# A gated graph convolution on eight cores: distances from one rounded product, gate biases written by ScalarE, another order of loads and first steps

## The chip, the cores and the metric

The kernel runs on the eight cores of one Trainium2 chip, each with its own TensorE (PE), VectorE (DVE), ScalarE (ACT), GpSimd (POOL) and a DMA queue that SyncE (SP) fills. The cores work on their own batches and send each other nothing. The metric is the device time in microseconds of the slowest core, median of several executions.

## What is computed

The input x is 32 batches of 256 nodes with 128 features, adj a 0/1 matrix of 256x256 for each batch. Four blocks follow each other, each on the layer-normed result of the one before and added to it: a gated graph convolution, 30 steps of a small feed-forward recurrence, graph attention, and a mixture of heads. Only the first is touched:

```python
xc = jnp.transpose(x, (0, 2, 1))
h = _bn(_conv1d(xc, conv1_w, 0), bn1_g, bn1_b, bn1_m, bn1_v)
h = jax.nn.relu(h)
h = _bn(_conv1d(h, conv2_w, 8), bn2_g, bn2_b, bn2_m, bn2_v)      # 17 taps
x_conv = jnp.transpose(jax.nn.relu(h + xc), (0, 2, 1))
s = x @ w_se.T + b_se                                             # 3 columns
sq = jnp.sum(s * s, axis=-1)
dist = sq[:, :, None] + sq[:, None, :] - 2.0 * jnp.einsum('bnd,bmd->bnm', s, s)
A = jnp.exp(-dist) * mask                                         # mask is adj
msg = jax.nn.relu(x @ w_msg.T + b_msg)
x_nmp = jnp.einsum('bnm,bmd->bnd', A, msg)
x_in = jnp.concatenate([x_conv, x_nmp], axis=-1)
gi = x_in @ w_ih.T + b_ih
gh = x @ w_hh.T + b_hh
...
r = jax.nn.sigmoid(gi_r + gh_r)
z = jax.nn.sigmoid(gi_z + gh_z)
nn_ = jnp.tanh(gi_n + r * gh_n)
return (1.0 - z) * nn_ + z * x
```

## The kernel before

Each core takes B = 8 batches through the stage `gated_conv`, four of them its own (four more serve as heads of later blocks), one after the other. A batch is two tiles of 128 nodes. Every engine has one list of instructions, written out by hand in the functions `sync`, `gpsimd`, `scalar`, `vector` and `tensor`; semaphores join them. There is no scheduler: what stands first in an engine's list is issued first, and what waits holds all behind it.

On TensorE, turn n (n = 0 to 8) brings in batch n and finishes batch n-1. Its order is: `turn` (transposes of the normed x into p_xT), `turn_adj` (transposes of adj), the first 8 of 17 taps of the convolution of batch n-1 (`convolve`), `bring_in` (the 3-column product for s and the first convolution, both into p_h1), `messages`, the other 9 taps, `distances` of batch n, and `gates` of batch n-1 (first the product A x msg into p_nmp, then the gates). Most products are made of three matmuls of rounded halves (`product`: upper x upper, upper x rest, rest x upper; type F32R, one pass each); `cut` on VectorE makes the halves. The product for the distances and A x msg are plain float32, which runs in passes.

The distance product uses 35 rows: s in rows 0 to 2 and s squared in rows 32 to 34 (`dist_r`, from ScalarE), against s and the constant -0.5 (`dist_l`, copied by VectorE). A second, one-column product with `negatives` gives minus the squared norm of each node into p_nmp, which ScalarE copies (`nsq`) and uses as the bias of two exponentials, one for each tile. The biases of gates and messages are added in PSUM by matmuls of three-row bf16 parts (`bias3`) with ones; the parts are split on VectorE (`biases`) and moved by three DMAs.

The start: SP's queue loads x of batch 0, all of w_first (conv1, messages, recurrent gate weights), x of batch 1, adj 0, both halves of the conv weights, w_ih, adj 1, x of batches 2 to 7, and then waits for the bias parts. The weights of later stages wait for GpSimd's zero fills (`zeroed`), and adj 2 and later stand behind them. GpSimd does, in this order: constants, the root for batch 0 (a power of -0.5), zeroes, roots for batches 1 to 3, `build_constants` (zero fills and tables for later stages), and only then for each batch a root, `difference` (x minus candidate), `update` (adding to x) and the next norm's root. VectorE's `step(n)` closes batch n-2 (`close`, `closed`) ahead of its own `bring_in(n)`.

In turn 5 VectorE also makes weights for the next stage (`next_weights`). The next stage's work begins in the lists during the last turn.

## Time and profile before

| | us |
|---|---|
| median of 3 executions | 638.49 (637.67 to 639.01) |
| the profiled execution's own time | 638.18 |
| span of its slowest core (core 1), first to last instruction | 636.3 |
| the other cores' spans | 631.9 to 635.3 |
| convolution stage, about | the first 160 |
| TensorE busy | 594.3 (93%) |
| VectorE, ScalarE, GpSimd busy | 469.7, 379.2, 355.9 |

A page of the profile has the busy time of each engine, the span in 40 slices, the chain of work that ended last, and the costliest groups. Busy time over the whole span says little here: the stages have different limits, so windows and the timelines of single engines are read instead. In a timeline a row is: start in us from the span's start, duration in us, engine, line, operation, out<-in, shapes, count; in brackets the idle time before it and who ended it. Matmuls overlap (a row of 0.28 us may be followed 0.12 later), so the distance of starts counts, not the duration.

### The profile page before, as it was taken

The page shows a single profiled execution, that of the slowest core. Times are in us where ns is not written, and L with a number is a line of the kernel's source. Part 1 is how long each engine was busy: PE and PEld are TensorE (multiplying, and loading weights), DVE is VectorE, ACT ScalarE, POOL GpSimd, SP SyncE. Part 2 cuts the span into 40 slices and gives each one's busy share as a digit, 9 for nine tenths or more (in the row PEclk, how much of TensorE's full clock was granted, in tenths as well). Part 3 has the DMA queues.
Part 4 walks back from the last instruction along what each step waited for, and adds up shares of the span by engine and source line. Part 5 has one row for each costly group of instructions (what it writes and reads, how often), then busy time and mean ns, then how long its engine had stood idle before and what let it go on. Part 6 is the DMA issues. An engine that isn't in the chain of part 4 may idle for free. (4 is left out here: it accounts for less than half of the span.)

```text
span 636.3 us, 13561 instructions; the slowest of 8 cores (631.9 to 636.3 us)
## 1 busy us (share of the span) xinstructions
PE 594.3 (93%) x4655; PEld 424.1 (67%) x4655; DVE 469.7 (74%) x1531; ACT 379.2 (60%) x1027; POOL 355.9 (56%) x607
## 2 busy tenths in 40 slices
PE   2879999998899999999999999997999999999995
PEld 1768888888577777777777777774656546655663
DVE  4672555446889999999999999996577875573354
ACT  1212333333588898888988889881766576434221
POOL 2370111111689999999999999994188731011242
PEclk9989999999999999999999999998899989998899
DMA  7120001000000000000000000000000000000000
GB/s 210 37 56 8 18 1 33 2 1 1 0 2 2 2 2 2 1 3 0 2 2 1 3 1 2 2 2 1 1 1 3 1 2 2 3 2 2 1 9 26
DMA packets 9016, 7.06 MB, mean 11 GB/s; under 512 B 2933, under 2 KB 8438, under 8 KB 8950
## 3 DMA queue, kind: packets, MB, share of 16 engines
q1 hardware_dynamic: 8448, 6.19, 3.6%
q8 instruction: 39, 0.64, 0.4%
q14 instruction: 27, 0.22, 0.1%
q10 hardware_dynamic: 502, 0.02, 0.0%
HBM read 5.67 MB, written 0.52 MB: 10 GB/s over the span
## 5 line engine op out<-in xcount | busy, mean ns | idle before, releaser
L871 POOL TENSOR_TENSOR r_scale<-r_spread,minus_half 128x2 f32<-128x2 f32 x240 | 169.2, 705 | 31.0 <-DVE r_spread L991 18.9
L60 DVE BATCH_NORM_STATS2 r_bn<-r_h 128x6 f32<-128x256 f32 x240 | 103.4, 431 | 8.9 <-ACT r_h L934 2.4
L934 ACT ACTIVATE r_h<-r_h 128x256 f32<-128x256 f32 x240 | 98.3, 410 | 0.0
L877 POOL TENSOR_SCALAR r_h<-r_h,r_scale 128x128 f32<-128x128 f32 x210 | 79.5, 378 | 0.0
L973 DVE TENSOR_SCALAR r_h<-r_h,r_scale 128x128 f32<-128x128 f32 x240 | 72.8, 304 | 1.6 <-POOL r_scale L871 1.6
L914 PE MATMUL c_gate<-ffn_w,r_hT 128*128 128x128 f32 x384 | 68.3, 300 | 0.0
L914 PEld LDWEIGHTS c_gate<-ffn_w,r_hT 128*128 128x128 f32 x384 | 50.0, 190 | 11.5
L991 DVE TENSOR_SCALAR r_spread<-r_bn 128x2 f32<-128x2 f32 x240 | 50.8, 212 | 0.1
L83 POOL TENSOR_TENSOR rstd<-var,minus_half 128x2 f32<-128x2 f32 x24 | 17.5, 731 | 59.2 <-DVE var L77 59.2
L930 ACT ACTIVATE r_t<-c_gate 128x256 f32<-128x256 f32 x92 | 35.4, 384 | 11.2 <-PE c_gate L914 4.6
L207 PE MATMUL c_conv<-g_h1u,g_w2u 128*128 128x256 f32 x136 | 41.0, 301 | 0.0
L2584 POOL TENSOR_TENSOR t_u_rstd<-t_u_var,minus_half 128x8 f32<-128x8 f32 x4 | 6.6, 1641 | 60.3 <-DVE t_u_var L2302 60.3
L208 PE MATMUL c_conv<-g_h1r,g_w2u 128*128 128x256 f32 x136 | 39.8, 293 | 0.0
L209 PE MATMUL c_conv<-g_h1u,g_w2r 128*128 128x256 f32 x136 | 39.7, 292 | 0.0
L2224 DVE TENSOR_REDUCE t_top<-t_maxima 128x4 f32<-128x1024 f32 (+1 forms) x24 | 29.3, 1222 | 11.8 <-PE t_maxima L1325 11.6
L986 DVE SCALAR_TENSOR_TENSOR r_h<-r_t,c_gate 128x256 f32<-128x256 f32 x92 | 37.0, 402 | 0.0
L914 PE MATMUL c_conv<-ffn_w,r_hT 128*128 128x128 f32 x192 | 34.2, 300 | 0.0
L914 PE MATMUL c_nmp<-ffn_w,r_hT 128*128 128x128 f32 x192 | 34.2, 300 | 0.0
L914 PE MATMUL c_dist<-ffn_w,r_hT 128*128 128x128 f32 x192 | 34.2, 300 | 0.0
L900 PE MATMUL c_h<-ident,r_h 128*128 128x128 f32 x160 | 31.2, 277 | 1.8 <-POOL r_h L877 1.8
L900 PE MATMUL c_xT<-ident,r_h 128*128 128x128 f32 x160 | 31.7, 280 | 1.1 <-POOL r_h L877 1.1
L944 ACT ACTIVATE r_hT<-c_adj 128x256 f32<-128x256 f32 x80 | 30.3, 379 | 1.4 <-PE c_adj L900 1.4
(409 smaller groups left out, 1514.8 us busy)
## 6 DMA issues: line engine op xcount, KB each, us to landing
g_adj<-in_adj SPq DMA_DIRECT2D x8, 256.0 KB, 3.3
x<-in_x SPq DMA_DIRECT2D x8, 128.0 KB, 6.9
g_w<-in_conv SPq DMA_DIRECT2D x1, 576.0 KB, 10.6
g_w<-in_conv SPq DMA_DIRECT2D x1, 512.0 KB, 9.2
out<-x SPq DMA_DIRECT2D x4, 128.0 KB, 1.8
g_w<-in_wih SPq DMA_DIRECT2D x1, 384.0 KB, 11.1
w_late<-in_w_late SPq DMA_DIRECT2D x1, 322.0 KB
g_w<-in_w_first SPq DMA_DIRECT2D x1, 320.0 KB, 3.2
```

The lines of the kernel that those rows point to most:

```text
L60: return dve.bn_stats(six, two_tiles.rearrange("p t d -> p d t"))
L207: pe.matmul(out, su, mu, start=start, stop=False, skip_group_check=True)
L208: pe.matmul(out, su, mr, start=False, stop=False, skip_group_check=True)
L209: return pe.matmul(out, sr, mu, start=False, stop=stop, skip_group_check=True)
L871: pool.tensor_tensor(scale[:, g, :], spread[:, g, :], c["minus_half"][:, 0:TG], ALU.pow)\
L877: pool.tensor_scalar(h[:, g, a, :], h[:, g, a, :], scale[:, g, a:a + 1], 1.0, ALU.mult, ALU.mult)\
L900: last = pe.transpose(p_hT(m)[:, a, :], h[:, g, a, :], ident[:, :])
L914: last = pe.matmul(bank[:, a, :], hT[:, g, a, :], w[:, :], start=False, stop=True, skip_group_check=True)
L934: act.activation(h[:, g, :, :], h[:, g, :, :], ACT.Silu).then_inc(silu_done, 1)
L973: dve.tensor_scalar(h[:, g, a, :], h[:, g, a, :], scale[:, g, a:a + 1], 1.0, ALU.mult, ALU.mult)\
L986: dve.scalar_tensor_tensor(h[:, g, :, :], t[:, g, :, :], 0.01, source, ALU.mult, ALU.add)\
L991: dve.tensor_scalar(spread[:, g, :], bn6[:, g, 2::3], D * LN_EPS, None, ALU.add)\
```

## The change

Seven edits, all in the convolution stage:

- Distances: s, s squared and their rounding rests are stacked into 70 rows, with s copies in rows 0 to 8 and squares in rows 32 to 40 and 64 to 69. ScalarE writes `dist` in three activations, after h1 and no longer ahead of it; VectorE rounds it (`dist_u`) and takes halves or rests by row masks (`rest`) in three instructions. One F32R matmul for each tile then gives the whole exponent; the one-column products, `nsq` and the second exponential go.
- Gate biases: TensorE makes them once (`first_bias`), ScalarE keeps them (`gate_bias`) and writes both tiles' 512 columns into PSUM for each later batch (`fill_gates`), behind the candidate's tanh. The two 512-column bias matmuls of each batch go. The two message-bias matmuls become one.
- The weights for s and their bias come with `cols` in one load instead of four small ones.
- SP's order: conv1's weights and the first half of the conv weights come before the rest; adj 2 and 3 come before the late weights.
- The bias parts are moved by ScalarE's queue.
- The first turns are written out: VectorE cuts the first half of the conv weights and does `bring_in(0)` ahead of `biases`; the cut of w_ih and the statistics of batch 3 go into `step(1)`, behind `bring_in(1)`. TensorE does the first 8 taps of batch 0 before the messages.
- 19 unread 512-column matmuls (`early`) stand on TensorE ahead of and between its first products.

```diff
-COLS = 16
+K2 = 64 + 2 * SE
+COLS = 16 + 1 + K2
...
+        bse, wse = cols[0:K2, 16:17], cols[:, 17:17 + K2]
...
+        warm = sb("warm", [P, P], BF16)
...
-        dist_l, dist_r = sb("dist_l", [K2, 2, N]), sb("dist_r", [K2, 2, N])
-        nsq = sb("nsq", [P, 2, J])
+        dist, dist_u = sb("dist", [K2, 2, N]), sb("dist_u", [K2, 2, N], F32R)
+        dist_l, dist_r = sb("dist_l", [K2, 2, N], F32R), sb("dist_r", [K2, 2, N], F32R)
+        rest, later_rest = sb("rest", [K2, 2]), sb("later_rest", [32, 1])
+        gate_bias = sb("gate_bias", [P, G])
...
-            sp.dma_start(w1[:, :], d["w_first"]).then_inc(w1_loaded, 16)
+            sp.dma_start(w1[:, W1], d["w_first"][:, W1]).then_inc(w1_loaded[0], 16)
+            sp.dma_start(w2[:, W2_HALVES[0]], d["conv2"][:, W2_HALVES[0]]).then_inc(w2_loaded[0], 16)
+            sp.dma_start(w1[:, W1_REST], d["w_first"][:, W1_REST]).then_inc(w1_loaded[1], 16)
             load_x(1)
+            sp.dma_start(w2[:, W2_HALVES[1]], d["conv2"][:, W2_HALVES[1]]).then_inc(w2_loaded[1], 16)
             load_adj(0)
-            for k in range(2):
-                sp.dma_start(w2[:, W2_HALVES[k]], d["conv2"][:, W2_HALVES[k]]).then_inc(w2_loaded[k], 16)
             sp.dma_start(w3[:, :].rearrange("p (a n) -> p a n", a=2), d["wih"].rearrange("(a p) n -> p a n", p=P))\
               .then_inc(w3_loaded, 16)
             load_adj(1)
             for b in range(2, B):
                 load_x(b)
-            sp.wait_ge(parts_done, 5)
-            for n in range(3):
-                sp.dma_start(bias3[n:n + 1, 0:BIASES].rearrange("o (p k) -> o p k", k=ROW_PIECE), row_parts[:, n, :])\
-                  .then_inc(parts_moved, 16)
+            for b in (2, 3):
+                load_adj(b)
             sp.wait_ge(zeroed, ZEROED)
             load_later(sp, d, c, later_loaded)
-            for b in range(2, NEXT_WEIGHTS + 1):
+            for b in range(4, NEXT_WEIGHTS + 1):
...
+            pool.memset(dist_l[:, :, :].bitcast(F32), -0.5).then_inc(consts_set, 1)
+            pool.memset(dist_r[:, :, :].bitcast(F32), -0.5).then_inc(consts_set, 1)
...
+            def keep_xT(b, q):
                 act.wait_ge(s["xT_psum"], b + 1)
                 act.activation(xT[:, q, :], p_xT[:, 0:N], ACT.Copy).then_inc(s["xT_ready"], 1)
+            def move_parts():
+                act.wait_ge(parts_done, 5)
+                for n in range(3):
+                    act.dma_start(bias3[n:n + 1, 0:BIASES].rearrange("o (p k) -> o p k", k=ROW_PIECE),
+                                  row_parts[:, n, :]).then_inc(parts_moved, 16)
+            def bring_in(b, q):
                 act.wait_ge(s["s_psum"], b + 1)
                 if b == 0:
-                    act.wait_ge(wse_loaded, 16 * 4)
-                act.activation(dist_r[0:32, q, :], p_h1[0:32, N:2 * N], ACT.Identity, bias=bse[0:32, 0:1])
-                act.activation(dist_r[32:K2, q, :], p_h1[32:K2, N:2 * N], ACT.Square, bias=bse[32:K2, 0:1])\
-                   .then_inc(s["dist_r_ready"], 1)
-                if b == 0:
                     act.wait_ge(bn_ready, 1)
+                    act.wait_ge(cols_loaded, 16)
                 act.activation(h1[:, q, :], p_h1[:, 0:N], ACT.Relu, bias=bn_shift[:, 0, :],
                                scale=bn_scale[:, 0, :]).then_inc(s["h1_ready"], 1)
+                after(act, s["dist_r_ready"], b - 1)
+                after(act, s["dist_l_ready"], b - 1)
+                act.activation(dist[0:32, q, :], p_h1[0:32, N:2 * N], ACT.Identity, bias=bse[0:32, 0:1])
+                act.activation(dist[32:64, q, :], p_h1[32:64, N:2 * N], ACT.Square, bias=bse[32:64, 0:1])
+                act.activation(dist[64:K2, q, :], p_h1[64:K2, N:2 * N], ACT.Square, bias=bse[64:K2, 0:1])\
+                   .then_inc(s["dist_kept"], 1)
...
             def distances(b, q):
-                act.wait_ge(s["nsq_psum"], b + 1)
-                act.activation(nsq[:, q, :], p_nmp[:, N:N + J], ACT.Copy).then_inc(s["nsq_ready"], 1)
                 act.wait_ge(s["dist_psum"], b + 1)
-                act.wait_ge(s["nsq_ready"], b + 1)
-                for j in range(J):
-                    act.activation(expo[:, q, j, :], p_dist[:, j * N:(j + 1) * N], ACT.Exp, scale=2.0,
-                                   bias=nsq[:, q, j:j + 1]).then_inc(s["expo_ready"], 1)
+                act.activation(expo[:, q, :, :], p_dist[:, :].rearrange("p (j n) -> p j n", j=J), ACT.Exp, scale=2.0)\
+                   .then_inc(s["expo_ready"], 1)
...
+            def fill_gates(b):
+                act.wait_ge(s["cand_ready"], b)
+                act.wait_ge(s["gate_filled"], 1)
+                act.activation(p_gate[:, :, :], gate_bias[:, :].rearrange("p (o n) -> p o n", o=1)
+                               .broadcast_to([P, J, G]), ACT.Copy).then_inc(s["gate_filled"], 1)
+            keep_xT(0, 0)
+            bring_in(0, 0)
+            move_parts()
+            messages(0, 0)
+            keep_gate_bias()
+            keep_adj(0)
+            keep_xT(1, 1)
+            distances(0, 0)
...
+                    fill_gates(n)
...
+                dve.wait_ge(s["dist_kept"], b + 1)
+                dve.tensor_copy(dist_u[:, q, :], dist[:, q, :]).then_inc(s["dist_half"], 1)
+                if b == 0:
+                    dve.wait_ge(rest_made, 8)
+                after(dve, s["dist_psum"], b - 1)
+                dve.wait_ge(s["dist_half"], b + 1)
+                dve.scalar_tensor_tensor(dist_r[0:64, q, :], dist_u[0:64, q, :].bitcast(F32), rest[0:64, 0:1],
+                                         dist[0:64, q, :], ALU.mult, ALU.add).then_inc(s["dist_r_ready"], 1)
+                for r in (slice(0, 32), slice(64, K2)):
+                    last = dve.scalar_tensor_tensor(dist_l[r, q, :], dist_u[r, q, :].bitcast(F32), rest[r, 1:2],
+                                                    dist[r, q, :], ALU.mult, ALU.add)
+                last.then_inc(s["dist_l_ready"], 1)
...
+                if n == 1:
+                    cut_weights(5, w3_loaded, w3[:, :], w3u[:, :], w3r[:, :], w3_cut)
+                    own_stats(3)
...
+            batch_norms()
+            cut_weights(1, w1_loaded[0], w1[:, W1], w1u[:, W1], w1r[:, W1], w1_cut)
             cut_input(0, 0)
-            batch_norms()
+            half = W2_HALVES[0]
+            cut_weights(2, w2_loaded[0], w2[:, half], w2u[:, half], w2r[:, half], w2_cut)
+            bring_in(0, 0)
+            biases()
             own_stats(1)
-            biases()
-            bring_in(0, 0)
             normalise(1)
-            for k in range(2):
-                half = W2_HALVES[k]
-                cut_weights(2 + k, w2_loaded[k], w2[:, half], w2u[:, half], w2r[:, half], w2_cut)
+            cut_weights(3, w1_loaded[1], w1[:, W1_REST], w1u[:, W1_REST], w1r[:, W1_REST], w1_cut)
+            half = W2_HALVES[1]
+            cut_weights(4, w2_loaded[1], w2[:, half], w2u[:, half], w2r[:, half], w2_cut)
+            cut_input(1, 1)
+            own_stats(2)
             weigh(0, 0)
...
-            own_stats(2)
-            cut_weights(4, w3_loaded, w3[:, :], w3u[:, :], w3r[:, :], w3_cut)
-            own_stats(3)
...
+            def early(count):
+                for _ in range(count):
+                    pe.matmul(p_conv[:, :], warm[:, :], warm[:, :].rearrange("p (o n) -> p o n", o=1)
+                              .broadcast_to([P, 4, P]), start=True, stop=True, skip_group_check=True)
...
             def messages(b, q):
                 if b == 0:
                     pe.wait_ge(parts_moved, 16 * 3)
+                    pe.wait_ge(w1_cut, 2)
+                pe.matmul(p_xT[:, N:2 * N].rearrange("p (j d) -> p j d", j=J), c["ones3"][0:3, :],
+                          bias3[:, G:G + D].rearrange("p (o n) -> p o n", o=1).broadcast_to([3, J, D]),
+                          start=True, stop=False, skip_group_check=True)
                 for j in range(J):
                     part = p_xT[:, N + j * D:N + (j + 1) * D]
...
+            def first_bias():
+                for j in range(J):
+                    last = pe.matmul(p_gate[:, j, :], c["ones3"][0:3, :], bias3[:, 0:G], start=True, stop=False,
+                                     skip_group_check=True)
+                last.then_inc(s["bias_psum"], 1)
...
             def distances(b, q):
-                after(pe, s["nmp_ready"], b - 1)
                 pe.wait_ge(s["dist_r_ready"], b + 1)
+                pe.wait_ge(s["dist_l_ready"], b + 1)
                 if b == 0:
-                    pe.wait_ge(consts_set, 5)
-                for j in range(J):
-                    last = pe.matmul(p_nmp[:, N + j:N + j + 1], dist_r[:, q, j * P:(j + 1) * P], negatives[:, :],
-                                     start=True, stop=True)
-                last.then_inc(s["nsq_psum"], 1)
-                pe.wait_ge(s["dist_l_ready"], b + 1)
-                after(pe, s["expo_ready"], b * J)
+                    pe.wait_ge(consts_set, 4)
+                after(pe, s["expo_ready"], b)
                 for j in range(J):
                     last = pe.matmul(p_dist[:, j * N:(j + 1) * N], dist_l[:, q, j * P:(j + 1) * P], dist_r[:, q, :],
...
+                pe.wait_ge(s["gate_filled"], b + 1)
                 if b == 0:
                     pe.wait_ge(w3_cut, 1)
                 w3p = [parts(w3u, w3r, slice(None), slice(a * 3 * D, (a + 1) * 3 * D)) for a in range(2)]
                 for j in range(J):
-                    pe.matmul(p_gate[:, j, :], c["ones3"][0:3, :], bias3[:, 0:G], start=True, stop=False,
-                              skip_group_check=True)
...
+            pe.wait_ge(ones_done, 4)
+            early(9)
+            turn(0, 0)
+            early(2)
+            bring_in(0, 0)
+            early(8)
+            convolve(0, 0, range(0, PAD))
+            messages(0, 0)
+            first_bias()
+            turn_adj(0, 0)
+            turn(1, 1)
+            distances(0, 0)
+            convolve(0, 0, range(PAD, TAPS))
+            bring_in(1, 1)
+            turn_adj(1, 1)
+            messages(1, 1)
+            distances(1, 1)
+            gates(0, 0)
+            for n in range(2, B + 1):
```

In the order listings below, c_... are the PSUM buffers and g_... the stage's SBUF tiles. Three places matter. First, TensorE at the end of a turn: the last tap of batch n-1, distances, A x msg, gates. Before:

```order
L209 MATMUL c_conv<-g_h1u,g_w2r 128x256
L696 MATMUL c_nmp<-g_negatives,g_dist_r 128x1 x2
L702 MATMUL c_dist<-g_dist_r,g_dist_l 128x256 x2
L712 MATMUL c_nmp<-g_aT,g_msg 128x256 x2
L720 MATMUL c_gate<-bias,ones 128x512
L207 MATMUL c_gate<-g_w1u,g_xTu 128x256
```

After:

```order
L210 MATMUL c_conv<-g_h1u,g_w2r 128x256
L770 MATMUL c_dist<-g_dist_r,g_dist_l 128x256 x2
L778 MATMUL c_nmp<-g_aT,g_msg 128x256 x2
L208 MATMUL c_gate<-g_w1u,g_xTu 128x256
L209 MATMUL c_gate<-g_w1r,g_xTu 128x256
```

The one-column products and the 512-column bias matmuls are gone, and the distance product is still one instruction for each tile. Second, ScalarE from the end of one turn to `bring_in` of the next (nn is the candidate's tanh, g_xT the copy that `bring_in` on TensorE reads). Before:

```order
L434 ACTIVATE g_rz<-c_gate 128x512
L439 ACTIVATE g_nn<-g_cand 128x256
L393 ACTIVATE g_xT<-c_xT 128x256
L397 ACTIVATE g_dist_r<-c_h,g_bse 32x256
L398 ACTIVATE g_dist_r<-c_h,g_bse 3x256
L402 ACTIVATE g_h<-c_h,g_bn_shift,g_bn_scale 128x256
```

After:

```order
L452 ACTIVATE g_rz<-c_gate 128x512
L457 ACTIVATE g_nn<-g_cand 128x256
L467 ACTIVATE c_gate<-g_gate_bias 128x1024
L405 ACTIVATE g_xT<-c_xT 128x256
L418 ACTIVATE g_h<-c_h,g_bn_shift,g_bn_scale 128x256
L422 ACTIVATE g_dist<-c_h,cols 32x256
L423 ACTIVATE g_dist<-c_h,cols 32x256
L424 ACTIVATE g_dist<-c_h,cols 6x256
```

The fill of both gate tiles now stands between nn and the copy of xT, and h1 ahead of the rows for the distances, which are three. Third, VectorE in the start, around the statistics of batch 2 and 3, for which GpSimd's roots and tables wait. Before:

```order
L515 TENSOR_TENSOR g_aT<-g_expo,adjT 128x512
L60 BN_STATS x_stats<-x 128x6
L77 TENSOR_SCALAR var<-x_stats 128x2
L199 CAST g_w3u<-g_w 128x768
L201 TENSOR_TENSOR g_w3r<-g_w,g_w3u 128x768
L60 BN_STATS x_stats<-x 128x6
L77 TENSOR_SCALAR var<-x_stats 128x2
L199 CAST g_xTu<-g_xT 128x256
L201 TENSOR_TENSOR g_xTr<-g_xT,g_xTu 128x256
L507 COPY g_dist_l<-g_dist_r 32x256
L199 CAST g_h1u<-g_h 128x256
L201 TENSOR_TENSOR g_h1r<-g_h,g_h1u 128x256
```

After:

```order
L200 CAST g_h1u<-g_h 128x256
L202 TENSOR_TENSOR g_h1r<-g_h,g_h1u 128x256
L551 CAST g_dist_u<-g_dist 70x256
L557 SCALAR_TENSOR_TENSOR g_dist_r<-g_dist_u,g_rest,g_dist 64x256
L560 SCALAR_TENSOR_TENSOR g_dist_l<-g_dist_u,g_rest,g_dist 32x256
L560 SCALAR_TENSOR_TENSOR g_dist_l<-g_dist_u,g_rest,g_dist 6x256
L200 CAST g_w3u<-g_w 128x768
L202 TENSOR_TENSOR g_w3r<-g_w,g_w3u 128x768
L61 BN_STATS x_stats<-x 128x6
L78 TENSOR_SCALAR var<-x_stats 128x2
L580 SCALAR_TENSOR_TENSOR g_pre<-c_conv,g_bn_scale,g_xT 128x256
L200 CAST g_convTu<-g_convT 128x256
```

The cut of w_ih (g_w3u, g_w3r) and the last statistics moved from ahead of `bring_in(1)` to behind it. GpSimd's list is the same at that point: roots for batches 1 to 3, the tables, then `difference`.

## Rows read from the trace of the kernel before

**Rows 1.** Windows: busy us (x) of PE, PEld, DVE, ACT, POOL; PEclk; DMA; GB/s.

```profile
41.00:51.00 10.00, 6.48 (x31) 6.12 (x31) 3.33 (x10) 1.29 (x3) 5.00 (x15) 0.66 0.29 81
...
63.40:145.00 81.60, 81.60 (x546) 69.50 (x544) 39.65 (x115) 26.71 (x65) 12.58 (x17) 1.00 0.04 11
```

**Rows 2.** Timeline of TensorE, turn 6 from bring_in to the gates.

```profile
116.82 0.39 PE L207 MATMUL c_h<-g_xTu,g_w1u 128*128 128x256 f32 x1
...
117.80 0.28 PE L209 MATMUL c_xT<-g_w1u,g_xTr 128*128 128x128 f32 x1
...
118.16 0.33 PE L207 MATMUL c_xT<-g_w1u,g_xTu 128*128 128x128 f32 x1
...
121.57 0.28 PE L208 MATMUL c_conv<-g_h1r,g_w2u 128*128 128x256 f32 x1
121.69 0.28 PE L209 MATMUL c_conv<-g_h1u,g_w2r 128*128 128x256 f32 x1
...
123.40 1.13 PE L712 MATMUL c_nmp<-g_aT,g_msg 128*128 128x256 f32 x4
124.46 0.39 PE L720 MATMUL c_gate<-bias,ones 3*128 3x512 bf16 x1
124.78 0.38 PE L207 MATMUL c_gate<-g_w1u,g_xTu 128*128 128x256 f32 x1
...
125.40 0.27 PE L209 MATMUL c_gate<-g_w1u,g_xTr 128*128 128x128 f32 x1
...
125.92 0.39 PE L207 MATMUL c_gate<-g_w1u,g_xTu 128*128 128x256 f32 x1
```

**Rows 3.** Timelines of ScalarE and VectorE, from turns 5 and 6.

```profile
97.51 0.42 ACT L439 ACTIVATE g_nn<-g_cand 128x256 f32<-128x256 f32 x1 [0.94 <-DVE g_cand L523]
...
114.41 0.42 ACT L439 ACTIVATE g_nn<-g_cand 128x256 f32<-128x256 f32 x1 [0.95 <-DVE g_cand L523]
114.73 0.37 ACT L393 ACTIVATE g_xT<-c_xT 128x256 f32<-128x256 f32 x1
117.47 0.47 ACT L397 ACTIVATE g_dist_r<-c_h,g_bse 32x256 f32<-32x256 f32 x1 [2.37 <-PE c_h L209]
...
119.17 0.60 ACT L412 ACTIVATE adjT<-c_adj 128x512 f32<-128x512 f32 x1
...
101.24 0.41 DVE L539 SCALAR_TENSOR_TENSOR g_mix<-g_rz,g_diff 128x256 f32<-128x256 f32 x1
...
115.14 0.66 DVE L199 CAST g_xTu<-g_xT 128x256 fp32r<-128x256 f32 x1 [0.76 <-ACT g_xT L393]
115.83 0.42 DVE L201 TENSOR_TENSOR g_xTr<-g_xT,g_xTu 128x256 fp32r<-128x256 f32 x1
116.17 0.42 DVE L539 SCALAR_TENSOR_TENSOR g_mix<-g_rz,g_diff 128x256 f32<-128x256 f32 x1
...
118.51 0.27 DVE L507 COPY g_dist_l<-g_dist_r 32x256 f32<-32x256 f32 x1
```

**Rows 4.** Timeline of TensorE in the start: its two waits, and matmuls after one.

```profile
17.86 0.28 PE L673 MATMUL c_xT<-bias,ones 3*128 3x128 bf16 x1 [3.72 <-DMA bias<-g_row_parts]
...
44.79 1.09 PE L635 MATMUL c_adj<-ident,g_adj 128*128 128x128 f32 x4 [3.52 <-DMA g_adj<-in_adj]
...
46.53 0.41 PE L208 MATMUL c_conv<-g_h1r,g_w2u 128*128 128x256 f32 x1
46.75 0.41 PE L209 MATMUL c_conv<-g_h1u,g_w2r 128*128 128x256 f32 x1
```

**Rows 5.** Timelines of SP's queue, GpSimd and VectorE in the start.

```profile
13.12 2.56 SPq L321 DMA_DIRECT2D bias<-g_row_parts  x3
...
27.84 0.53 POOL L127 MEMSET w_q<- 128x512 f32 x1
...
44.20 0.73 POOL L364 TENSOR_TENSOR g_diff<-g_xn,g_nn 128x256 f32<-128x256 f32 x1
...
30.46 2.11 DVE L507 COPY g_dist_l<-g_dist_r 32x256 f32<-32x256 f32 x1 [2.69 <-ACT g_dist_r L398]
```

111 lines of the change are left out of this document (61 added, 50 removed).

## The prediction

> **What bounds the kernel now.** The change touches only the convolution stage, the first 160 us of the span, so I first cut the span into stretches and read each one's busy time and clock [rows 1]. From 63.4 to 145 us TensorE is busy 81.60 of 81.60 us at the full clock, while VectorE has 39.65 and ScalarE 26.71: five turns (3 to 7; turn n brings in batch n and finishes batch n-1) of some 16.3 us each, in which only TensorE counts. Nothing behind the stage is touched, and the next one starts when the last batches are done, so what this stage loses or gains should reach the end unchanged. From 41 to 51 the granted clock is 0.66 on the mean, so part of that stretch ran at 1.2 GHz, and there the conv matmuls are 0.22 apart. Then TensorE's timeline in one turn [rows 2], the other engines in the same turn [rows 3], and the start, where TensorE does wait: 3.72 us for the bias rows, 3.52 us for an adjacency load [rows 4], and GpSimd builds tables for the later stages in the middle of it [rows 5].
>
> **Part 1: TensorE work taken out of a turn.** I go by start to start, since the durations overlap; the conv matmuls follow each other at 0.12 (121.57 and 121.69).
> Distances: from the last conv matmul (121.69) to L712 (123.40) is 1.71 us: four one-column products and four passes of the full-precision distance product. Afterwards two rounded 256-column matmuls stand there. The nearest rows are the conv matmuls, which have the same type and width: 0.12 each, plus a switch of about 0.1, so 0.46 in all. Saved 1.25. If the 70-row product still went in several passes, the saving would be 0.5; that is the lower end.
> Gate biases: the first L720 holds the queue for 0.32 (124.46 to 124.78); the second stretches 125.40 to 125.92, 0.52 where 0.11 is usual, so 0.41. Both go: 0.73.
> Message bias: 117.80 to 118.16 is 0.36 instead of 0.11; the one wider bias matmul gives 0.05 back: 0.2.
> Together **2.18 us a turn**, if nothing else comes late.
>
> **Part 2: what the other engines get for it.** ScalarE writes the gate biases into PSUM (fill_gates, 128x1024), right after nn and ahead of the next batch's xT copy. No row has this width: 256 columns take 0.37 and 512 take 0.60 [rows 3], so 0.22 more per 256, and 1.04 for 1024; 0.8 to 1.4 are its bounds. Queued behind it is xT, and behind that VectorE's cut of xT and the whole closing of the batch before. In the row's turn xT would start at 115.7 instead of 114.73. The first half of the cut took 0.66 while GpSimd's difference ran beside it; a microsecond later that is over and I let it take 0.27, as the copy L507 does, so the cut ends at 116.85 instead of 116.25. TensorE wants it at 116.82: a wait of **0.1**. The closing starts some 0.6 later, so VectorE is free for bring_in at 119.1 instead of 118.6.
> bring_in on VectorE is now two cuts of h1, one copy and three scalar-tensor-tensor instructions, in place of one copy and the cuts. At 0.33 to 0.45 apart (mix, L539, takes 0.42) it ends near 121.25. ScalarE's three activations (0.47 each, as L397, the h1 one first) end at 119.5 and do not hold it up. TensorE asks for the distances at 121.7. Cover 0.45 us, so no wait, but a thin one. The other two deadlines (convT and nmpT cut before the last gate products) keep 0.8 and 0.5.
> So a plain turn saves 2.1. In turn 5 VectorE first makes the next stage's weights: there mix came 3.73 us after nn instead of 1.76 [rows 3]. That eats the cover: I count 0.3 of wait at the product and 0.6 at the distances; this turn saves 1.3. Turns 3 to 7: 4 x 2.1 + 1.3 = **9.7 us**. Turn 8 (the gates of batch 7) saves nothing: TensorE waits there on VectorE, which is already in the next stage's list.
>
> **Part 3: the start.** The new order gets the first conv half done early. But the message product that follows wants the bias rows in SBUF. Their splitting on VectorE now stands behind the cut of half the conv weights and behind bring_in; by the durations of before it ends near 13.7, as an estimate, where it was about 10.5. Their DMAs go from ScalarE's queue, not from SP's, where they stood behind all loads (issued 13.12 to 15.68, used at 17.86). I take 18 for their arrival: no gain. TensorE has idled for some 4 us by then, as long as before the low-clock stretch [rows 4], so I let it start at the low level. From there to the end of the second batch's conv1 product lie 10.9 us at the low level, 6.5 at the full one (27 conv matmuls at 0.22 or 0.12 are most of it). Call that end T: 25 to 29, I take **27.4**.
> The bias DMAs were used 2.2 us after the last of them left SP's queue [rows 4, 5]. The Trainium skill, "DMA: Bandwidth & Descriptors" (Queues, rings and completion order), says that an engine takes turns between queues by packets. By that rule rows sent from ScalarE's queue need not stand behind SP's loads, T would be about a microsecond earlier and the sum 1 us lower.
> Now the step that eats the start's gain. own_stats(3) has moved behind bring_in(1) and the cut of w3 on VectorE, and GpSimd's table building stands behind the root that waits for it. The tables begin at 27.84 and, with one root of 0.7 behind them, end where the difference of batch 0 begins, at 44.20 [rows 5]: 15.7 us without the root. That was little more than a microsecond after nn was ready. Now: bring_in(1) ends at T+3.5, w3 and the statistics at T+5.5, the root at T+6.2, tables to T+21.8, a root, the difference to T+23.3. Behind it VectorE closes batch 0 (mix, upd, GpSimd's add, statistics) and only then does bring_in(2): T+25.6 to T+27.8. TensorE finishes the second conv half some 6 us sooner and waits there for the distances of batch 2; then 5 us of products, 1.5 to 2.4 more at the low level after such a pause. Turn 2 ends near T+34.8 = **62.2**, against 63.4 before. Gain 1.2, from 4 to -1 over the range of T. The wait of 3.52 us for the adjacency load is gone (those loads now stand ahead of the late weights), but this one takes its place.
> A rule that speaks against the change: in the start a VectorE copy of 32x256 took 2.11 us (L507) beside GpSimd's fill of a table [rows 5], against 0.27 in a later turn (118.51) [rows 3]. The Trainium skill, "GPSIMD Engine Reference" (Specifications), says GpSimd's SBUF interfaces are shared with VectorE, with contention for instructions with two SBUF inputs. By that rule the three new two-input instructions could each lose up to 1.8 us beside the tables. But bring_in(1) ends before the tables start and bring_in(2) begins after them, so I add nothing.
>
> **The sum.** 9.7 + 1.2 = 10.9, less 0.2 for the warm-up matmuls in front of the first transposes. The profiled execution took 638.2, the median is 638.5, so I subtract from the profiled one: **627.5 us**.
>
> **Rivals.**
> A, the start pays: bias rows early, TensorE at the full clock from the first conv half on. T near 22, turn 2 ends near 56: another 6 us, **621.5**. For it: the rounds of unread matmuls stand exactly in the gaps. Against it: the wait for the bias rows has no cover. 0.18.
> B, the chain takes TensorE's place: fill_gates at 1.4 us or VectorE's six instructions 0.1 slower each makes TensorE wait about a microsecond in every turn (cover 0.45 and -0.1), or the rounded product takes more passes, so that the change saves less than it says: five turns lose 5 us, **632.5**. 0.20.
> C, slower: the table building pushes everything. If T came at 38 instead of 27.4, all that the turns save is given back, and beyond that each microsecond of T is one of time; at T = 40 it would be **640**. That needs the bias rows or the second half of the conv weights 10 us late. For it: VectorE now has the splitting, a norm and a cut more ahead of that second half; against it: the bias rows, last of that queue's start, were used at 17.86 [rows 4]. 0.06, of which 0.02 lies within 0.2%.
> The forecast itself: 0.56, 624.5 to 630.5 by its own bounds.
>
> **How the numbers follow.** Faster by over 0.2% (1.3 us, about what a measurement can tell from no change): the forecast, A and B, 0.94. Same 0.02, slower 0.04. The range 621.5 to 633.5 leaves out C, the lower half of A and a quarter of B, 0.18.
>
> **What would show it.** Right: turns of 14.0 to 14.2 us between 63 and 130 with TensorE full; two distance matmuls 0.12 apart; GpSimd's tables ending at about 49 and TensorE waiting some 6 us for them ahead of the distances of batch 2; low clock just behind. Wrong: distances waited for in every turn (B); no wait in turn 2 (A); tables ending after 58 (C).

## The result, and the profile after

| | before | after |
|---|---|---|
| median of 4 executions each, us | 638.75 (637.67 to 640.22) | 630.34 (627.94 to 631.44) |
| ratio, 95% interval | 1 | 0.9866 (0.9841 to 0.9892) |
| profiled execution: span of the slowest core | 636.3 (core 1) | 629.7 (core 7) |
| the other cores | 631.9 to 635.3 | 619.9 to 625.3 |

8.4 us faster, where 11.0 were forecast (627.5); 630.34 lies inside the range. Executions that were disturbed are left out of the ratios, and of the times of the experiments.

The cores differ by some microseconds, so from here on I give marks as the median of the eight cores of a profiled execution, and rows from the slowest core unless another is named. Marks: T (the last matmul of batch 1's conv1 product starts), the end of turn 2, the start of turn 7, the first instruction of the next stage on TensorE.

| us | T | end of turn 2 | turns 3 to 6 | next stage begins | median span |
|---|---|---|---|---|---|
| before | 28.6 | 62.3 | 65.4 | 160.6 | 633.1 |
| after | 28.2 | 63.7 | 56.6 | 150.7 | 623.1 |

So the stage gained 9.9 us, and the typical core kept it (10.0 at the end). The turns gained more than forecast, the start lost 1.4 where it should have gained 1.2.

**The turns.** First the two windows that answer to [rows 1] (core 7, same columns):

```profile
41.00:51.00 10.00, 9.22 (x54) 7.78 (x54) 6.33 (x12) 3.01 (x6) 8.34 (x19) 0.85 0.20 33
63.40:145.00 81.60, 77.74 (x571) 72.58 (x569) 51.35 (x155) 36.97 (x76) 15.82 (x21) 1.00 0.04 11
```

VectorE and ScalarE do 12 and 10 us more in the second window than in [rows 1]; TensorE is not full there any more: it waits in turn 5, and the last turn, with its wait, now falls into the window. Then TensorE in turn 6 (it answers to [rows 2]):

```profile
107.09 0.38 PE L690 MATMUL c_xT<-ident,g_xn 128*128 128x128 f32 x2
...
110.61 0.62 PE L725 MATMUL c_h<-g_xT,cols 128*70 128x256 f32 x2
111.31 0.39 PE L208 MATMUL c_h<-g_xTu,g_w1u 128*128 128x256 f32 x1
...
111.87 0.28 PE L736 MATMUL c_xT<-bias,ones 3*128 3x256 bf16 x1
...
112.80 0.33 PE L208 MATMUL c_conv<-g_h1u,g_w2u 128*128 128x256 f32 x1
...
115.95 0.28 PE L210 MATMUL c_conv<-g_h1u,g_w2r 128*128 128x256 f32 x1
116.07 0.43 PE L770 MATMUL c_dist<-g_dist_r,g_dist_l 70*128 70x256 f32 x2
116.34 1.03 PE L778 MATMUL c_nmp<-g_aT,g_msg 128*128 128x256 f32 x4
117.02 0.47 PE L208 MATMUL c_gate<-g_w1u,g_xTu 128*128 128x256 f32 x1
...
120.70 0.38 PE L690 MATMUL c_xT<-ident,g_xn 128*128 128x128 f32 x2
```

From L690 to L690 13.61 us, where a turn took 16.17. Taken apart at the same places in both kernels (start to start, median of the cores):

| stretch of turn 6 | before | after | saved | forecast |
|---|---|---|---|---|
| transposes, first conv half | 3.60 | 3.52 | 0.08 | 0 |
| first product on xT to message bias | 1.10 | 1.25 | -0.15 | -0.1 |
| message products | 1.18 | 0.93 | 0.25 | 0.2 |
| second conv half | 3.14 | 3.14 | 0 | 0 |
| last conv matmul to the message sum (L712, L778) | 1.71 | 0.40 | 1.31 | 1.25 |
| message sum and gates | 5.44 | 4.36 | 1.08 | 0.73 |

ScalarE and VectorE in the same turn (they answer to [rows 3]):

```profile
108.83 0.42 ACT L457 ACTIVATE g_nn<-g_cand 128x256 f32<-128x256 f32 x1 [0.94 <-DVE g_cand L575]
109.15 1.01 ACT L467 ACTIVATE c_gate<-g_gate_bias 128x1024 f32<-128x1024 f32 x1
110.10 0.37 ACT L405 ACTIVATE g_xT<-c_xT 128x256 f32<-128x256 f32 x1
...
114.57 0.48 DVE L557 SCALAR_TENSOR_TENSOR g_dist_r<-g_dist_u,g_rest,g_dist 64x256 fp32r<-64x256 f32 x1
114.97 0.96 DVE L560 SCALAR_TENSOR_TENSOR g_dist_l<-g_dist_u,g_rest,g_dist 32x256 fp32r<-32x256 f32 x2
```

The fill took 1.01 (estimate 1.04). dist_l ends at 115.93 and TensorE uses it at 116.07: 0.14 of cover (the time from its being ready to its use), not 0.45. xT ends at 110.47 and is used at 110.61.

**The start.** TensorE's waits up to turn 2, in its timeline (they answer to [rows 4]; the idle time before an instruction stands in brackets):

```profile
19.20 0.28 PE L736 MATMUL c_xT<-bias,ones 3*128 3x256 bf16 x1 [2.69 <-DMA bias<-g_row_parts]
32.66 0.47 PE L770 MATMUL c_dist<-g_dist_r,g_dist_l 70*128 70x256 f32 x2 [2.27 <-DVE g_dist_r L557]
40.66 0.69 PE L208 MATMUL c_gate<-g_w3u,g_convTu 128*128 128x384 f32 x1 [3.58 <-DVE g_convTr L202]
49.57 0.39 PE L208 MATMUL c_h<-g_xTu,g_w1u 128*128 128x256 f32 x1 [0.78 <-DVE g_xTr L202]
57.93 0.77 PE L770 MATMUL c_dist<-g_dist_r,g_dist_l 70*128 70x256 f32 x2 [3.48 <-DVE g_dist_r L557]
```

The last wait is the one forecast, with 3.48 us instead of 6. The third, 3.58 us, was not forecast. Its cause, in the timelines of VectorE and GpSimd (they answer to [rows 5]):

```profile
35.65 4.50 DVE L200 CAST g_convTu<-g_convT 128x256 fp32r<-128x256 f32 x1 [0.58 <-ACT g_convT L443]
40.18 0.42 DVE L202 TENSOR_TENSOR g_convTr<-g_convT,g_convTu 128x256 fp32r<-128x256 f32 x1
...
35.41 0.53 POOL L128 MEMSET w_q<- 128x512 f32 x1
...
39.95 0.34 POOL L136 MEMSET to_row<- 128x128 f32 x1
...
51.70 0.71 POOL L84 TENSOR_TENSOR rstd<-var,minus_half 128x2 f32<-128x2 f32 x1
52.38 0.74 POOL L380 TENSOR_TENSOR g_diff<-g_xn,g_nn 128x256 f32<-128x256 f32 x1
```

A cast that takes 0.29 in every later turn took 4.50, on all eight cores: it began 0.24 us behind GpSimd's eleven zero fills in a row (35.41 to 40.29) and ended 0.14 before they did. Behind them the selects (instructions that write patterns into the filled tables) run to 51.7, and only then comes the difference of batch 0, whose nn was ready at 46.7.

**The slowest core.** From the recurrence's last transpose to the end, core 7 took 207.6 us, the others 201.7 to 202.6; before, the eight took 200.2 to 203.6. The window from 440 to 560 of core 7:

```profile
440.00:560.00 120.00, 115.45 (x1446) 68.10 (x1444) 79.63 (x169) 70.81 (x124) 48.45 (x55) 0.91 0.01 2
```

And of core 0:

```profile
440.00:560.00 120.00, 114.50 (x1468) 67.09 (x1460) 82.35 (x175) 70.80 (x124) 50.05 (x56) 0.94 0.01 2
```

The sixth number behind the length of the window is the granted clock: 0.91 on core 7, 0.94 on core 0, and 0.97 to 0.99 on the other six. The change doesn't touch this stage. One core had a lower clock there, and the time is that of the slowest.

### The profile page after: what moved, and what is told of

It reads as the page before. It is cut to its first block and busy times, and to the rows that moved or that the text cites. A ratio compares the mean times of both kernels' runs of the same rounds, so it can differ in the third digit from the quotient of the medians.

```text
span 629.7 us, 13500 instructions; the slowest of 8 cores (619.9 to 629.7 us)
## 1 busy us (share of the span) xinstructions
PE 586.8 (93%) x4604; PEld 419.8 (67%) x4604; DVE 479.5 (76%) x1558; ACT 385.9 (61%) x1027; POOL 358.8 (57%) x612
## 5 line engine op out<-in xcount | busy, mean ns | idle before, releaser
L952 POOL TENSOR_TENSOR r_scale<-r_spread,minus_half 128x2 f32<-128x2 f32 x240 | 169.2, 705 | 30.9 <-DVE r_spread L1072 18.8
L981 PE MATMUL c_adj<-ident,r_h 128*128 128x128 f32 x160 | 31.2, 277 | 0.0
```

The source lines that it names most:

```text
L952: pool.tensor_tensor(scale[:, g, :], spread[:, g, :], c["minus_half"][:, 0:TG], ALU.pow)\
L981: last = pe.transpose(p_hT(m)[:, a, :], h[:, g, a, :], ident[:, :])
```

## Experiments

All start from the changed kernel. Their marks, together (ratio to the kernel before, with its interval; a single execution has none):

| | T | end of turn 2 | turns 3 to 6 | next stage | ratio | us |
|---|---|---|---|---|---|---|
| changed kernel | 28.2 | 63.7 | 56.6 | 150.7 | 0.987 (0.984 to 0.989) | 630.3 |
| e1 tables earlier | 27.8 | 55.8 | 56.6 | 142.9 | 0.974 (0.970 to 0.978) | 622.5 |
| e2 fills earlier | 28.2 | 59.5 | 56.6 | 146.8 | 0.978 (0.972 to 0.984) | 625.7 |
| e3 selects later | 28.1 | 59.7 | 56.8 | 146.8 | 0.977 (0.973 to 0.981) | 624.9 |
| e10 two inputs | 27.9 | 63.7 | 56.6 | 151.0 | | 629.3 |
| e8 fills at the start | 31.8 | 56.7 | 56.6 | 143.7 | 0.977 (0.974 to 0.981) | 624.8 |
| e4 no warm-up | 26.8 | 63.6 | 56.6 | 151.3 | 0.982 (0.978 to 0.987) | 627.4 |
| e7 bias rows early | 25.5 | 53.4 | 56.6 | 140.6 | 0.972 (0.966 to 0.978) | 622.8 |
| e5 full distances | 29.6 | 67.2 | 59.1 | 156.2 | 0.990 (0.987 to 0.992) | 632.6 |
| e6 bias products | 26.8 | 65.7 | 58.5 | 155.1 | 0.993 (0.990 to 0.995) | 635.1 |
| e11 two fills | 27.6 | 62.0 | 60.9 | 156.1 | | 633.0 |
| e9 combined | 23.8 | 51.1 | 56.6 | 138.1 | 0.967 (0.964 to 0.970) | 618.1 |
| e12 copy first | 25.2 | 51.1 | 54.6 | 135.1 | 0.962 (0.959 to 0.964) | 613.3 |

The marks are those of one profiled execution each. Where two versions have the same start, T still differs by up to 1.4 us (e9, e12), and the end of turn 2 by 1.7 between the changed kernel and e11, whose edit takes nothing out of the start. A difference of that size in the start need not come from the edit; the turns repeat to some hundredths.

### What holds the start: e1, e2, e3

e1, GpSimd's tables ahead of the root of batch 3:

```diff
-            for b in range(1, 4):
+            for b in range(1, 3):
                 own_norm.root(pool, b)
             build_constants(pool, c, zeroed, masks)
+            own_norm.root(pool, 3)
```

> The changed kernel, with one step moved on GpSimd: the tables for the later stages are built behind the root of batch 2's norm instead of behind that of batch 3's, so some 9.6 us earlier (they began at 35.41, the root of batch 2 ended at 25.8). Theory (the tables hold the start): TensorE loses its wait of 3.58 us for the convolution's cut (that cast took 4.50 us beside the fills) and its wait of 3.48 us for the distances of batch 2; the fills now lie beside the cut of h1 of batch 1, which should end about 1 us later. Turn 2 ends 6 us earlier, near 57.7 on the median core instead of 63.7, and the kernel takes about 624.5 us instead of 630.3. Rival (the low clock holds the start, and the waits only fill up what it leaves): the waits go, but TensorE is as late as before, 629 to 631.

Turn 2 ended at 55.8, 7.8 us earlier, 1.8 more than expected, and the time fell by as much. On its slowest core the difference begins at 44.73 and waits for nn alone:

```profile
44.73 0.74 POOL L381 TENSOR_TENSOR g_diff<-g_xn,g_nn 128x256 f32<-128x256 f32 x1 [0.98 <-ACT g_nn L458]
```

Both waits are gone there (0.2 is left at the gates). The rival falls: the clock from 20 to 41 stayed at 0.66 and the gain came all the same. From 41 to 63 it was 0.97 there, where the changed kernel has 0.86; that may be where the 1.8 us beyond the forecast come from, but no run separates it.

e2, the tables split, only the fills ahead (build_constants ends behind the fills, fill_constants holds the selects):

```diff
-            for b in range(1, 4):
+            for b in range(1, 3):
                 own_norm.root(pool, b)
             build_constants(pool, c, zeroed, masks)
+            own_norm.root(pool, 3)
+            fill_constants(pool, c, masks)
```

> The changed kernel, with the tables in two parts: the fills (4.9 us) behind the root of batch 2, the selects (11.4 us) where all of it was, behind the root of batch 3. Theory (fills lock VectorE's casts, selects only hold GpSimd): the cast of the convolution takes 0.3 to 0.7 us instead of 4.50, the cast of h1 of batch 1 now ends with the last fill, about 1 us late; the wait at the gates goes; the selects end near 47, so the difference of batch 0 comes 4.8 us earlier and of the 3.48 us at the distances about 1.2 are left. Turn 2 ends 4.9 us earlier, about 58.8; 625.5 us. Rival (selects slow VectorE as much as fills): the cast stays above 3 us and the wait at the gates stays; turn 2 ends near 62, 629.

The cast of the convolution took 0.56 to 0.57 on every core, the wait at the gates is gone, and turn 2 ended 4.2 us earlier (4.9 expected); the cast of h1 of batch 1, which now met the fills, took 1.69 on the slowest core (0.70 to 1.69 on the eight). At the distances of batch 2 up to 3.5 us are still waited, more than the 1.2 expected, since TensorE now asks earlier.

e3, the fills as they were, the selects behind the closing of batch 0:

```diff
                     next_norm.root(pool, n - 1)
+                if n == 1:
+                    fill_constants(pool, c, masks)
```

> The changed kernel, with the fills where they were and the selects (11.4 us) moved behind the closing of batch 0 on GpSimd. Theory: the wait of 3.58 us at the gates stays, since the cast of the convolution still meets the fills (4.50 us); the difference of batch 0 follows its tanh at once, and the wait of 3.48 us for the distances of batch 2 goes. Turn 2 ends 3.5 us earlier, about 60.2; 627 us. Rival (the difference is not what the distances wait for): the wait of 3.48 us stays and the time with it, 630.

The cast took 4.50 again and the wait at the gates stayed (3.7), but turn 2 ended 4.0 us earlier. So moving either part alone gives about 4 us, and moving both gives e1's 7.8.

### What a fill does to VectorE: e10, e8

e10, the stalled cast made by an instruction with two inputs (in batch 0 only):

```diff
-                cut(dve, convT[:, q, :], convTu[:, q, :], ...
+                    dve.scalar_tensor_tensor(convTu[:, q, :], convT[:, q, :], 0.0, convT[:, q, :], ALU.mult, ALU.add)
```

> The changed kernel, in which the cast of batch 0's convolution (4.50 us beside the fills) is made by a scalar-tensor-tensor instruction that reads the same tile twice (times 0, plus itself): the same result from an instruction with two inputs in SBUF. Theory: the fills lock out whatever VectorE reads from SBUF, so it takes 4.5 us too, and turn 2 ends at 63.7 on the median core. Rival: what is locked out is the fast form of a one-input cast alone; this one then takes 0.5 to 0.9 us, the wait of 3.58 us at the gates goes, and turn 2 ends near 61 (the difference still waits for the tables' end at 51.7).

VectorE's timeline, beside fills that ran from 35.92 to 40.81 (GpSimd's last one is below):

```profile
36.16 0.43 DVE L584 SCALAR_TENSOR_TENSOR g_convTu<-g_convT 128x256 fp32r<-128x256 f32 x1 [0.58 <-ACT g_convT L443]
36.62 0.42 DVE L587 TENSOR_TENSOR g_convTr<-g_convT,g_convTu 128x256 fp32r<-128x256 f32 x1
36.97 0.69 DVE L567 TENSOR_TENSOR g_aT<-g_expo,adjT 128x512 f32<-128x512 f32 x1
37.57 3.10 DVE L200 CAST g_nmpTu<-g_nmpT 128x256 fp32r<-128x256 f32 x1
...
40.47 0.34 POOL L136 MEMSET to_row<- 128x128 f32 x1
```

Three instructions with two inputs pass beside the fills in their usual 0.43, 0.42 and 0.69; the next one-input cast stops until the fills end. On this point the rival is right and I was wrong. But the end of turn 2 did not move (63.7, where the rival had 61): the gates came some 2 us earlier, and the whole of it went into the wait for the distances (4.8 on core 4), because the difference still came at 52.2. Taking the stall away alone is worth nothing while the selects hold the difference.

The Trainium skill, "GPSIMD Engine Reference" (Specifications), says that GpSimd's SBUF interfaces are shared with VectorE, with contention for instructions in a 2-port mode or with two SBUF inputs; "VectorE: DVE Perf Modes" (Mode 2×_2P) says that a one-source instruction between SBUF tiles can read through both ports, which a tensor-tensor instruction cannot. The trace agrees on the first kind (4.50 and 3.10 us), if the cast runs in that mode; beside fills it shows no contention for two inputs (0.42). The prediction had taken only the second kind from that sentence. Beside the selects both are slower; in e1, whose selects run from 30.60 to 41.05, the same two instructions took 0.69 and 0.87:

```profile
36.60 0.69 DVE L200 CAST g_convTu<-g_convT 128x256 fp32r<-128x256 f32 x1 [0.58 <-ACT g_convT L444]
37.32 0.87 DVE L202 TENSOR_TENSOR g_convTr<-g_convT,g_convTu 128x256 fp32r<-128x256 f32 x1
```

e8, on e1, with the tables split as in e2: the fills at 8.7 us, the selects where e1 has the tables:

```diff
+            build_constants(pool, c, zeroed, masks)
             for b in range(1, 3):
                 own_norm.root(pool, b)
-            build_constants(pool, c, zeroed, masks)
+            fill_constants(pool, c, masks)
             own_norm.root(pool, 3)
```

> The tables in two parts again: the fills (4.9 us) at 8.7, in GpSimd's first idle stretch, beside VectorE's cut of the first conv weights, the selects behind the root of batch 2, ahead of that of batch 3. Theory (a fill locks a cast out until the row of fills ends): VectorE's cast of the conv weights, 128x1024, takes 4 us or more instead of 0.69, the first conv half and the bias rows come 3.5 us later, the second batch's conv1 product ends near 31 instead of 27.8, and turn 2 near 58.5; 625 us. Rival (the lock comes from the filling of one table only, or falls only on some casts): less than 1 us late, and without the fills behind the root of batch 2 turn 2 ends at 55, 622.

```profile
8.87 4.86 DVE L205 CAST g_w2u<-g_w 128x1024 fp32r<-128x1024 f32 x1
13.77 1.22 DVE L207 TENSOR_TENSOR g_w2r<-g_w,g_w2u 128x1024 fp32r<-128x1024 f32 x1
...
13.14 0.74 POOL L136 MEMSET to_row<- 128x128 f32 x1
```

The same lock on another cast, here on core 6: 4.86 instead of 0.69. It met this cast on four cores and the cast of xT just ahead of it on the other four (4.80 instead of 0.29); on core 1 the cast got in between two fills, after 2.39. T came 3.9 us later than in e1 (3.5 expected); turn 2 only 0.8, where 2.7 were expected, which fits tables that have no fills left in them and end earlier.

### What makes T: e4, e7

e4 drops `early(9)`, `early(2)` and `early(8)`.

> The changed kernel without the 19 unread matmuls at the start. My theory as predicted: the pause before the first message product brings the low clock by itself; the unread matmuls only delay the first transposes by 0.2 us; so the time is the same, 630, and the granted clock from 20 to 41 stays at 0.66. Rival: they are what changes the clock. Before, with a TensorE that had done next to nothing until 17.9, that stretch ran at 1.00; without them it would again, the second batch's conv1 product would end 3 to 5 us earlier, near 24, and the tables, which hang on it, with it: turn 2 ends near 59.5, 626.5 us.

T came 1.4 us earlier, not 3 to 5 and no more than it differs between e9 and e12, and turn 2 ended as in the changed kernel (63.6); the interval of its ratio overlaps the changed kernel's. The clock from 20 to 41 was 0.74 on its slowest core, not 0.66 as my theory had it, but from 41 to 63 it was 0.73, where the changed kernel has 0.86 (both by windows). The unread matmuls neither pay nor cost a measurable amount here.

e7, on e1, the splitting of the bias rows ahead of VectorE's first conv weights:

```diff
+            biases()
             half = W2_HALVES[0]
             cut_weights(2, w2_loaded[0], w2[:, half], w2u[:, half], w2r[:, half], w2_cut)
             bring_in(0, 0)
-            biases()
```

> The kernel with the tables behind the root of batch 2 (the first of these runs), and in it VectorE's splitting of the bias rows ahead of the cut of the first half of the conv weights instead of behind bringing in batch 0: 1.25 us of VectorE's time moved to some 5 us earlier. Theory: the rows then arrive near 16.2 instead of 18.3 to 19.2, when the first conv half ends (16.6, itself 1.2 later); TensorE's wait of 2.9 us for them goes, the second batch's conv1 product ends 2 us earlier (25.8 on the median core instead of 27.8), turn 2 ends near 53.8 instead of 55.8; 620.5 us instead of 622.5. If the pause is also what brings the low clock there, 2 us more. Rival (the second half of the conv weights, cut no earlier than before, takes the wait over): 27.5 and 55.5, the time as before within 1 us.

T 25.5, turn 2 53.4, as expected to 0.4 us. The time, 622.8, shows none of it: in this profile five of the eight cores had a last stage of 205.9 to 211.0 us against 199.7 for the shortest, and the slowest core's was 211.0. Between those executions the time went from 616.0 to 624.1.

### What the turns are made of: e5, e6, e11

e5 keeps the 70 rows in full precision (dist_l and dist_r without the F32R type):

> The changed kernel, with the 70 stacked rows kept in full precision instead of rounded, so that TensorE makes the distance product in several passes as before (the 70 rows and all of VectorE's work stay). Theory (as in the prediction, where a product of several passes left 0.5 of 1.25 us of the saving): the plain turn of 13.61 us becomes some 0.75 us longer, 14.36; five turns and the start cost about 5 us: 635. Rival (the saving came from the four one-column products and their reloads, not from the rounding): the turn stays within 0.2 us of 13.61, 631.

The turn became 14.23, 0.62 longer, all of it between the last conv matmul and the message sum (0.40 to 1.05). So of the 1.31 saved there half comes from rounding; the rest, 0.66, goes with the four one-column products: from the last conv matmul to the first distance product it was 0.67 before and is 0.12 in both kernels without them. The start came out later as well (turn 2 ended at 67.2, with a clock of 0.75 from 41 to 63 on the slowest core); why isn't shown. The next stage began 5.6 us later, and the time shows only 2.3 of that, since here no core lay far behind the others.

e6 leaves fill_gates, keep_gate_bias and first_bias out and puts this back into the gates:

```diff
                 for j in range(J):
+                    pe.matmul(p_gate[:, j, :], c["ones3"][0:3, :], bias3[:, 0:G], start=True, stop=False, ...
                     xTj = parts(...)
```

> The changed kernel with the gate biases made by TensorE again: two bias products of 512 columns in the gates of each turn, and ScalarE's fill of 128x1024 left out. Theory: the fill costs TensorE nothing, since nothing waits for the cut of xT in a plain turn, and the bias products cost what they did, 0.73 us a turn: 14.34 instead of 13.61, 634.5 in all. Rival (the fill in front of xT holds the chain that ends in the distances, so that part of what is saved is lost in it): the turn becomes less than 0.4 us longer, 632 or less.

Turn 6 took 14.14, 0.53 longer, less than the 0.73 expected. It is two terms: message sum and gates are 0.98 longer (5.34), and the first product on xT to the message bias is 0.37 shorter (0.88 instead of 1.25), since xT is copied without the fill ahead of it. So the fill did make TensorE wait, 0.37 us in each turn, hidden between two of its products. The time rose by 4.8, more than five such turns; 2.0 of that lie ahead of the end of turn 2 (65.7), and their cause isn't shown.

e11 makes the fill twice:

> The changed kernel with ScalarE's fill of the gate biases made twice in each turn, so that the copy of xT and all behind it come 0.95 us later. Theory (in a plain turn VectorE's last instruction of bringing in a batch ends 0.14 us before TensorE asks for the distances, so the chain has next to no cover): 0.8 us of wait in every plain turn, which takes 14.4 us instead of 13.61; 634. Rival (the cover is the 0.45 us of the prediction, or more): at most 0.5 us, 14.1.

14.68, 1.07 longer (0.8 expected). From the first fill to the copy of xT it is 2.01 on core 0, where the changed kernel has 0.95: the turn pays all of it, so there is no cover at all for xT. It is not lost at the distances but at the first product on xT (core 0):

```profile
114.26 0.62 PE L729 MATMUL c_h<-g_xT,cols 128*70 128x256 f32 x2 [0.91 <-ACT g_xT L406]
```

### The versions that beat both: e9, e12

e9, on e7: the rest of the weights cut before batch 1 is normalised, and the first eight fills (2.4 us) at 2.5 us, where both engines wait for loads.

```diff
+            first_fills(pool, c, zeroed, masks)
             pool.wait_ge(ones_done, 3)
...
-            own_stats(1)
-            normalise(1)
             cut_weights(3, ...
+            own_stats(1)
             half = W2_HALVES[1]
             cut_weights(4, ...
+            normalise(1)
```

> The kernel with the bias rows early (itself the changed kernel with the tables behind the root of batch 2), and two steps more: VectorE cuts the rest of the first weights and the second half of the conv weights before it normalises batch 1, and the first eight fills of the tables (2.3 us) stand at 2.5 us, where GpSimd waits for the first statistics and VectorE for the first load. Theory: TensorE's wait of 2.1 us for the rest of the first weights goes, the second batch's conv1 product ends 1.5 us earlier (24.0 on the median core, 25.5 there), the cast of h1 of batch 1 meets no fill (0.29 us instead of 1.05 to 1.69), and turn 2 ends at 50.5 instead of 53.4. The time: 619.5 instead of 622.8, if one core's last stage does not take it back. Rival (VectorE's list from the cut of w3 on holds the gates of batch 0 whatever comes before): turn 2 ends above 52.5, the time within 1 us.

T 23.8 and turn 2 51.1, where 24.0 and 50.5 were expected; 618.1 us. The cast of h1 still met a fill or a select (0.67 on core 3).

e12, on e9: ScalarE copies xT first, then fills.

```diff
                     candidate(n - 1)
+                    if inside(n + 1):
+                        keep_xT(n + 1, (n + 1) % 2)
                     fill_gates(n)
```

> The fastest kernel so far (618.7 us: tables earlier, bias rows earlier, weight cuts earlier), with one step more: ScalarE copies xT of the next batch first and fills the gate biases after it, instead of the other way round. Nobody needs the fill for some 6 us after that. Theory (in the changed kernel the fill makes TensorE wait about 0.37 us in every turn between the two products on xT, which took 1.25 us from first to bias with the fill ahead and 0.88 without any fill; and the chain behind it has next to no cover): plain turns of 13.25 us instead of 13.61; turn 4 (13.80) as short as they; turn 5 (15.59) 0.9 shorter. From the end of turn 2 to the start of turn 7 2.2 us less, 54.4 instead of 56.6; 616 us. Rival (the 0.37 us is TensorE's own, from the wider stack of rows): the turns stay at 13.6, the time within 1 us.

Turns of 13.16 to 13.24, turn 5 15.00 (14.7 expected), 54.6 for turns 3 to 6 (54.4 expected); 0.88 from the first product on xT to the message bias, as in e6. ScalarE's timeline of core 0:

```profile
93.85 0.42 ACT L463 ACTIVATE g_nn<-g_cand 128x256 f32<-128x256 f32 x1 [0.94 <-DVE g_cand L581]
94.17 0.36 ACT L411 ACTIVATE g_xT<-c_xT 128x256 f32<-128x256 f32 x1
94.44 1.02 ACT L473 ACTIVATE c_gate<-g_gate_bias 128x1024 f32<-128x1024 f32 x1
```

613.3 us (616 expected), 17 less than the changed kernel. Of these, 15.5 are in this stage (150.7 to 135.1). The other 1.5 are not: its eight cores' last stages were within 200.9 and 205.7, where the changed kernel's slowest took 207.6. That is luck of the executions as far as these runs show.

## Why the prediction was right, and where it was not

The time fell inside the range, on the likeliest case, with two errors that partly cancel (1.7 us too little for the turns, 2.6 too much for the start) and one term that was missing. That 630.3 is within 3 us of 627.5 is in part luck.

- **Turns 3 to 7: forecast 9.7, measured 11.4** (2.57, 2.37, 1.31, 2.56 by the marks, and turn 7 as turn 6); a plain turn took 13.61, where 14.0 to 14.2 were to show that I was right. The mechanism is the one forecast. The term that was mis-sized is the gate biases: 0.73 forecast, 1.08 measured, because the bias product also held the message sum in front of it (1.06 to 0.68; 0.96 again in e6, which puts the bias products back). I had read only what stood behind it.
- **Turn 5: 1.3 forecast, 1.31 measured**, with 0.3 of wait at the product and 0.95 at the distances (0.3 and 0.6 forecast). The sum is right by luck: a longer wait took back what a plain turn saved beyond the forecast. Turn 8: nothing forecast; turns 7 and 8 to the last gate saved 3.1 together, 0.6 beyond turn 7, and the next stage began 0.6 later behind it.
- **The wait behind the fill: 0.1 forecast.** Against the kernel before, the stretch is 0.15 longer; against the same kernel without a fill ahead of xT it is 0.37 (e6, e12), so more could be had there than I saw. The cover at the distances was 0.14 instead of 0.45. Rival B's place was right, its price wasn't reached; e11 shows that it would have been paid in full.
- **The start: a gain of 1.2 forecast, a loss of 1.4 measured. This is the step that failed.** Its chain was right: the end of turn 2 came 35.2 us behind the end of T's product (34.8 forecast), and e1 and e3 show that the tables hold it. Its sizes were not. The product ended at 28.4 instead of 27.4, mostly because the bias rows were used at 18.8 (19.2 on core 7) instead of 18. And I compared with the 63.4 of the slowest core of before, which was 1.1 late there against the median, 62.3. Since the mark varies by up to 1.7 us, the loss itself is not certain, but the forecast gain is missing.
- **"So I add nothing"**: I had weighed bring_in(1) and bring_in(2) and passed over the cut of the convolution between them, which lay beside the fills and took 4.50. My own row had the sign: L507, which I set beside a rule for two inputs, is a copy with one input, and its 2.11 us ended at 32.57, 0.14 before GpSimd's last fill did. It is this row of the kernel before:

```profile
32.37 0.34 POOL L135 MEMSET to_row<- 128x128 f32 x1
```

In the sum this did no harm: TensorE waited 3.6 at the gates and then only 3.5 at the distances, 7.1 where I had 6 at one place. e10 shows why: the tables' end sets the end of turn 2 either way.

- **The bias rows**: e7 shows that they were a price of the new order, 2.3 us of T and 2.4 at the end of turn 2, and that VectorE's list could have avoided it. My 18 failed on the splitting, which ended at 15.5, not 13.7; their DMAs were issued by 18.0. The Trainium skill, "DMA: Bandwidth & Descriptors" (Queues, rings and completion order), says that an engine takes turns between queues by packets. By that rule rows from a queue of their own come sooner, and it was 1.2 us from the last issue to the use, where it was 2.2 before. That fits, but doesn't show the turns as the cause: from 18.0 to 19.2 the DMA engines were busy 0.02 of the time, so the rows had next to nothing to take turns with.
- **The missing term**: 9.9 us were gained in the stage, 8.4 in the time. The forecast let a gain of this stage reach the end unchanged. On the median core it did (10.0); the time is that of the slowest of eight, and one of them lost up to 6 us at a lower clock in a stage that the change doesn't touch. It seems to happen more since the change: the slowest core lay behind the median core by 0.9 to 5.5 us in 33 executions of the kernel before (2.4 in the middle one), by 2.1, 3.4, 5.0 and 6.6 in the four of the changed kernel, and by up to 9.2 in e1's. But it isn't steady: of the profiles here some have no such core (e4, e5), one has five (e7). Why isn't shown.

## What to carry to other kernels

When a change moves a step, look at every instruction of the other engine that now falls beside it, not only at those that the change adds: here the one in between took 15 times its usual duration. Setup work on GpSimd belongs in a stretch where VectorE has no casts and nobody waits for GpSimd's next product; moved there in e9, eight fills only stretched two small steps of VectorE, to about 1 us on three cores. And an instruction that nobody needs for 6 us should not stand ahead of one that is needed next: swapping two lines of ScalarE's list was worth 0.4 us in every turn.

## What the runs showed of the hardware

A row of fills on GpSimd stops a one-input cast of VectorE between SBUF tiles until the row is over, or nearly (4.50, 3.10, 4.86 and 1.69 us for casts of 0.29 to 0.69, and 2.11 for a copy of 0.27 in the kernel before), while instructions with two inputs pass unslowed (0.42 to 0.69). It isn't without exception: in e8 one core's cast got in before the row's end, after 2.39. Selects don't stop either, but make each up to some 0.4 us longer (0.69 and 0.87 in e1). A cast beside fills can therefore be replaced by an instruction with two inputs that takes 0.43 instead of 0.29.
